# Routing weights of expert pairs 14 to 32 laid on the partitions by DMA through device memory

**Profiler page.** How to read it: one execution, slowest core, us unless ns; L and a number is a source line. 1 busy time by engine, 2 the same in 40 slices (tenths; PEclk the granted TensorE clock), 3 DMA queues, 4 the chain that set the end, 5 groups by cost and what they waited for, 6 DMA issues and landing times.

```text
span 219.3 us, 4959 instructions; the slowest of 8 cores (217.7 to 219.3 us)
## 1 busy us (share of the span) xinstructions
PE 197.7 (90%) x1869; PEld 151.4 (69%) x1869; DVE 171.1 (78%) x401; ACT 124.8 (57%) x298; POOL 62.1 (28%) x90
## 2 busy tenths in 40 slices
PE   0179999999899997999999999999898999999993
PEld 0135779885358474988888888886455759878781
DVE  2599739897857779969888789866888678798884
ACT  2566385444576165888887887644259212355472
POOL 4107069001051301435444343442131010352100
PEclk9999999999999999999999999999999999999999
DMA  6999799982004803998999970000000000000001
GB/s 145 193 199 197 162 279 288 319 300 79 0 0 124 214 4 79 269 305 259 294 325 290 321 208 36 1 3 0 0 0 0 3 0 4 0 3 0 0 3 48
DMA packets 14392, 27.15 MB, mean 124 GB/s; under 512 B 2528, under 2 KB 7456, under 8 KB 13856
## 3 DMA queue, kind: packets, MB, share of 16 engines
q1 hardware_dynamic: 14080, 25.78, 42.1%
q10 hardware_dynamic: 288, 1.05, 1.7%
HBM read 26.56 MB, written 0.26 MB: 122 GB/s over the span
## 4 chain that ended last, share of the span: by engine, by line
PE 61%; DVE 20%; ACT 5%; issue 4%; DMA 4%; POOL 3%; SPq 1%; POOLq 0%; DVEq 0%; ACTq 0%
PE PS L614 18%; PE PS L640 9%; PE PS L364 4%; DMA wreg<-l0w_dram 4%; PE PS L377 4%; PE PS L721 3%; PE PS L407 3%; PE PS L414 2%; PE PS L676 2%; PE PS L490 2%; PE PS L480 2%; PE PS L729 2%; PE PS L400 2%; PE PS L517 2%; DVE E L1252 2%
## 5 line engine op out<-in xcount | busy, mean ns | idle before, releaser
L614 PE MATMUL PS<-xT_hi,wreg 128*128 128x256 f16 x264 | 48.3, 273 | 0.0
L1206 POOL TENSOR_TENSOR hid<-hid 128x256 f16<-128x256 f32 x33 | 28.2, 856 | 46.6 <-ACT hid L811 46.6
L614 PE MATMUL PS<-xT_lo,wreg 128*128 128x256 f16 x132 | 36.0, 273 | 0.0
L1261 DVE SCALAR_TENSOR_TENSOR wreg<-stage,wreg 128x768 f16<-128x768 f32 x33 | 31.1, 949 | 0.0
L377 PE MATMUL PS<-zeros 128*128 128x512 bf16 x97 | 29.5, 393 | 0.0
L640 PE MATMUL PS<-wreg,hid 128*128 128x256 f16 x198 | 27.2, 273 | 0.9 <-ACT hid L811 0.5
L614 PEld LDWEIGHTS PS<-xT_hi,wreg 128*128 128x128 f16 x264 | 25.8, 98 | 3.1 <-issue 0.2
L811 ACT ACTIVATE wreg<-stage 128x768 f16<-128x768 f32 x33 | 27.3, 836 | 0.1
L811 ACT ACTIVATE hid<-hid 128x256 f16<-128x256 f32 (+1 forms) x41 | 16.2, 395 | 12.3 <-DVE hid L1548 11.4
L1543 DVE SCALAR_TENSOR_TENSOR hid<-PS,hid 128x256 f32<-128x256 f32 x33 | 13.9, 422 | 10.5 <-ACT hid L1020 10.3
L640 PEld LDWEIGHTS PS<-wreg,hid 128*128 128x128 f16 x198 | 19.0, 98 | 4.1 <-POOL hid L1206 1.0
(11 more groups left out here) (219 smaller groups left out, 399.7 us busy)
## 6 DMA issues: line engine op xcount, KB each, us to landing
stage<-experts_dram SPq DMA_DIRECT2D x33, 384.0 KB, 5.8
wreg<-ffn_w_dram SPq DMA_DIRECT2D x6, 384.0 KB, 6.0
wreg<-wq_dram SPq DMA_DIRECT2D x2, 1024.0 KB, 9.8
wreg<-woT_dram SPq DMA_DIRECT2D x2, 1024.0 KB, 15.9
wreg<-l0w_dram SPq DMA_DIRECT2D x4, 256.0 KB, 7.5
wreg<-wkcqT_dram SPq DMA_DIRECT2D x8, 128.0 KB, 4.6
kq<-picks_dram ACTq DMA_DIRECT2D x2, 512.0 KB, 5.5
wreg<-wqrT_dram SPq DMA_DIRECT2D x4, 192.0 KB, 6.5
```

The costliest lines, as they stand in the source:

```text
L614: last = pe.matmul(ps_gu[s][:, TOK * h:TOK * h + TOK], w16[:, w + off:w + off + P], xT[:, c], start=(k == 0), stop=(k == 5))
L1206: pool.tensor_tensor(b_lo[p % 2], b_h[p % 2], b_hi[p % 2], ALU.subtract).then_inc(S.h_lo, 1)
L1261: dve.scalar_tensor_tensor(w16[:, w + WCOLS:w + 2 * WCOLS], stage[:, p % STAGES], WSCALE, w16[:, w:w + WCOLS], ALU.mult, ALU.subtract).the ...
```

**Starting point.**

| what | value |
|---|---|
| median of 3 executions | 221.75 us (221.42 to 222.07) |
| the profiled execution's own time | 221.14 us |
| its span (slowest core) | 219.3 us (cores 217.7 to 219.3) |
| PE busy | 197.7 us, 90% |
| DVE busy | 171.1 us, 78% |
| ACT busy | 124.8 us, 57% |
| POOL busy | 62.1 us, 28% |
| bytes moved by DMA | 27.15 MB, mean 124 GB/s |

**Computes.**

```python
def _L0_ffn_ref(h, gate_w, gu_w, dp_w, sh_gate_w, sh_up_w, sh_down_w, sh_gate1_w):
    logits = x @ gate_w.T                                # 64 experts
    topv, topi = jax.lax.top_k(logits, TOP_K)            # 8
    rw = jax.nn.softmax(topv.astype(jnp.float32), axis=-1).astype(x.dtype)
    W = jnp.zeros((N, E), x.dtype).at[jnp.arange(N)[:, None], topi].set(rw)
    gu = jnp.einsum('nh,eih->nei', x, gu_w)
    gate, up = (gu[..., :I], gu[..., I:])
    inter = jax.nn.silu(gate) * up
    inter_w = inter * W[:, :, None]
    out = jnp.einsum('nei,ehi->nh', inter_w, dp_w)
    sh_inter = jax.nn.silu(x @ sh_gate_w.T) * (x @ sh_up_w.T)
    sh_out = sh_inter @ sh_down_w.T
    sh_g = jax.nn.sigmoid(x @ sh_gate1_w.T)
    out = out + sh_g * sh_out
```

**Patch.** For pairs 14 to 32 the routing matmul is gone. Instead, two 32-bit transposes after pair 1 put the 64 weights and the gate of each token in rows of PSUM, ScalarE copies the 65 rows to SBUF at pair 2 (`rows32`), and the load queue, after it has issued the load of pair 14, stores them in device memory (the gate's row twice in all). After the load of pair 15 it waits for the stores, and then after each load of pairs 15 to 19 issues up to four transfers that read two rows and write each of them on 64 partitions (`spread`, 128 KB each, 19 in all), in buffers that are free in the loop. VectorE multiplies by the spread in SBUF where it multiplied by PSUM; before pair 14 it waits for all 19. The second half of the table `picks` (512 KB) is no longer loaded.

```diff
@@ -44,6 +44,7 @@
 FCHUNKS = (2 * DC * FFN + FC * D) // WCOLS
 FFN_SLOT, STEP_SLOT = 5, 5 + FCHUNKS
 FFN_PAIR = 18
+SPREAD_FROM, SPREAD_AT, SPREAD_EACH = 14, 15, 4
 
 ROUNDING = [(what, c) for c in range(FCHUNKS) for what in ("exponent", "step", "add", "subtract", "test", "guard")]
 IN_FIRST = 2 * DC * FFN // WCOLS
@@ -266,6 +267,11 @@
 
         hid = [sb(f"hid{s}", [P, 1024])[:] for s in range(2)]
         hid.append(E[0])
+        spread = [(r, at) for r, lo, hi in ((kq[1], 0, 4), (PT_flat[0], 0, 4), (PT_flat[1], 0, 4), (E[0], 1, 4), (E[1], 1, 4)) for at in range(lo, hi)]
+        spread = [r[:, TOK * at:TOK * at + TOK] for r, at in spread]
+        spread += [opT[u][:, 2 * k:2 * k + 2].rearrange("p c q -> p (c q)") for u in TILE for k in range(2)]
+        rows32 = sb("rows32", [P, TOK])
+        rw_dram = nc.dram_tensor("rw_rows_dram", (NE, TOK), F32, kind="Internal").ap()
         b_sg = [r[:, 0:256] for r in hid]
         b_a = [r[:, 256:512] for r in hid]
         b_h = [r[:, 512:768] for r in hid]
@@ -347,6 +353,16 @@
                     c = FFN_LOAD[p]
                     sp.wait_ge(S.s2_done, FFN_SLOT + c + 1)
                     sp.dma_start(ffn_raw[c], ffn_w[:, c]).then_inc(ffn_loaded[c], 16)
+                if p == SPREAD_AT - 1:
+                    sp.wait_ge(S.rw_rows, 1)
+                    sp.dma_start(rw_dram[0:EXPERTS + 1], rows32[0:EXPERTS + 1]).then_inc(S.rw_stored, 16)
+                    sp.dma_start(rw_dram[EXPERTS + 1:NE], rows32[EXPERTS:EXPERTS + 1]).then_inc(S.rw_stored, 16)
+                if SPREAD_AT <= p:
+                    if p == SPREAD_AT:
+                        sp.wait_ge(S.rw_stored, 16 * 2)
+                    first = SPREAD_FROM + SPREAD_EACH * (p - SPREAD_AT)
+                    for q in range(first, min(first + SPREAD_EACH, PAIRS)):
+                        sp.dma_start(spread[q - SPREAD_FROM], rw_dram[2 * q:2 * q + 2].unsqueeze(1).broadcast_to([2, 64, TOK])).then_inc(S.rw_loaded, 16)
                 if p == L1_LOAD:
                     sp.wait_ge(S.a_done, TILES)
                     sp.dma_start(wproj_s, wproj).then_inc(S.l1_loaded, 16)
@@ -619,14 +635,7 @@
                 s = p % 2
                 if p >= 2:
                     pe.wait_ge(S.h32, p - 1)
-                if p < EXPERTS // 2:
-
-                    last = pe.matmul(ps_rw[s], pick[p // 16][:, P * (p % 16):P * (p % 16) + P], rwT[:], start=True, stop=True)
-                else:
-                    for u in TILE:
-                        for k in range(2):
-                            last = pe.matmul(ps_rw[s][:, P * u:P * u + P], rwt[u][:, 2 * EXPERTS + k:2 * EXPERTS + k + 1].broadcast_to([P, P]), ident_h[:],
-                                             start=(k == 0), stop=(k == 1))
+                last = pe.matmul(ps_rw[s], pick[p // 16][:, P * (p % 16):P * (p % 16) + P], rwT[:], start=True, stop=True)
                 last.then_inc(S.prod, 1)
 
             def expert_out(p):
@@ -650,13 +659,13 @@
                 pe.transpose(ps_rwT[u], rwt[u][:, 0:2 * EXPERTS], ident_h[:]).then_inc(S.m_rwT_ps, 1)
             keep_warm(WARM["gu"], 2)
             pe.wait_ge(S.m_rwT, TILES)
-            pe.wait_ge(S.picks, 16 * TILES)
+            pe.wait_ge(S.picks, 16)
             for p in range(2):
                 routing_in(p)
             for p in range(PAIRS):
                 if p and p + 2 < PAIRS:
                     expert_in(p + 2)
-                if p + 2 < PAIRS:
+                if p + 2 < SPREAD_FROM:
                     routing_in(p + 2)
                 expert_out(p)
                 if p == 1:
@@ -664,6 +673,8 @@
                     for u in TILE:
                         pe.wait_ge(S.l_kv, u + 1)
                         pe.transpose(ps_kv[u], rope[u], ident).then_inc(S.l_kvT_ps, 1)
+                    for u in TILE:
+                        pe.transpose(PS[0:EXPERTS + 1, 2, TOK + P * u:TOK + P * u + P], E[u][:, 128:128 + EXPERTS + 1], ident).then_inc(S.l_kvT_ps, 1)
 
 
             pe.wait_ge(S.l1_loaded, 16 * 4)
@@ -989,9 +1000,8 @@
             cross_copy(1, 1, 0)
             for h in range(2):
                 cross_exp(0, 1, h)
-            for u in TILE:
-                act.wait_ge(S.x_s_ps, count(1, u, 1))
-                act.dma_start(pick[u], picks[:, u]).then_inc(S.picks, 16)
+            act.wait_ge(S.x_s_ps, count(1, 0, 1))
+            act.dma_start(pick[0], picks[:, 0]).then_inc(S.picks, 16)
             for h in range(2):
                 cross_exp(1, 1, h)
             fold_in("xout")
@@ -1052,10 +1062,13 @@
                             for j in range(2):
                                 last = copy(kvd[u][64 * j:64 * j + 64, 0, b, 64 * j:64 * j + 64], ps_kv[u][64 * j:64 * j + 64, 64 * b:64 * b + 64])
                         last.then_inc(S.l_keys, 1)
+                if p == 2:
+                    act.wait_ge(S.l_kvT_ps, 2 * TILES)
+                    copy(rows32[0:EXPERTS + 1], PS[0:EXPERTS + 1, 2, TOK:2 * TOK]).then_inc(S.rw_rows, 1)
                 if p == 5:
                     act.wait_ge(S.vbc_zero, TILES)
                     for u in TILE:
-                        ones_channel(vbc[u], HD).then_inc(S.v_ones, 1)
+                        ones_channel(vbc[u], HD)
 
 
             act.preload_act_table(ACT.Exp)
@@ -1542,10 +1555,13 @@
                     dve.wait_ge(S.h32, p - 1)
                 r.step(s, dve.scalar_tensor_tensor(b_a[s], ps_gu[p % GU][:, TOK:2 * TOK], 1.0 / WSCALE, b_sg[s], ALU.mult, ALU.mult))
                 r.mine(s)
-                dve.wait_ge(S.prod, p + 1)
+                if p < SPREAD_FROM:
+                    dve.wait_ge(S.prod, p + 1)
+                if p == SPREAD_FROM:
+                    dve.wait_ge(S.rw_loaded, 16 * (PAIRS - SPREAD_FROM))
                 if p >= 2:
                     dve.wait_ge(S.h_lo, p - 1)
-                dve.tensor_tensor(b_h[s], ps_rw[s], b_a[s], ALU.mult).then_inc(S.h32, 1)
+                dve.tensor_tensor(b_h[s], ps_rw[s] if p < SPREAD_FROM else spread[p - SPREAD_FROM], b_a[s], ALU.mult).then_inc(S.h32, 1)
                 if p + AHEAD < PAIRS:
                     split_lo(p + AHEAD)
                 if p >= PAIRS - AHEAD:
...
```

More of the change, by code:

```diff
@@ L82 @@
 x_loaded ctx_loaded const_loaded mask_loaded router_loaded l1_loaded
-pool_init consts_ready prep sums_ps tern_ready v_ones
+pool_init consts_ready prep sums_ps tern_ready
 k_ctx k_ctx_ps k_ctxT k_x0 k_x1 k_vbx a_xr
@@ L89 @@
 m_var m_rstd m_xn m_xT_ps m_xT m_hi m_lg_ps m_negmax m_exp m_row m_rwT_ps m_rwT m_lo
-picks w_hi w_lo gu_ps sg prod h32 h_hi h_lo s2_done b_done
+picks rw_rows rw_stored rw_loaded w_hi w_lo gu_ps sg prod h32 h_hi h_lo s2_done b_done
 p_4_ps p_4 p_5_ps p_5 p_t_ps p_t f_ready
-l_rope l_kv l_kvT_ps l_kvT l_keys l_vals kvd_zero vbc_zero
+l_rope l_kv l_kvT_ps l_keys l_vals kvd_zero vbc_zero
 l_q_ps l_q l_s_ps l_sub l_exp l_sum l_p l_pt_ps l_pt l_cT_ps l_cT l_o_ps l_done
```

**Effect.** The kernel now needs 25.4% more time.

The kernel became much slower: 277.27 us (276.53 to 278.59) against 221.58 us before, a ratio of 1.2536 (95% interval 1.249 to 1.2583), or 55.7 us more. The prediction was 221.2 us with a range of 219.2 to 224.6.

The account below looks back on a forecast made before the run. The prediction took TensorE to set the time in the loop over pairs, at 2.08 us a pair. From 221.75 us it took 2.1 saved and added a 1.6 us stand: 221.2 us, range 219.2 to 224.6.

Parts of the forecast that it names:

- The saving: TensorE's path in the loop: routing matmuls gone from 18 pairs and the last pair, two transposes added, 2.0 to 2.2 us saved.
- VectorE's price: VectorE's multiplication in the loop: taking its other operand from SBUF costs the same 0.42 us.
- The stores: Load queue after pair 14's load: two stores near 92 us, behind loads landing in 5.7 us; queue stands until about 99.
- The spreads' rate: Transfers after the stores: 4.5 MB at 304 GB/s take 15 us, last spread landing near 114 to 117 us.
- The expert loads behind the spreads: Load queue: four expert loads, 1.6 MB, counted in the 4.5 MB; their lateness given no time in the likeliest sum.
- worst case: 1 KB packets move more slowly than 3 KB ones, expert loads come late: TensorE stands about 5 us, 224.6 us total.
- The size of the stand: TensorE at pair 14, waiting for the spreads: stands once for 1 to 3 us, likeliest 1.6 us.

**Why the prediction was wrong.**

**The main cause.** The change wrote each spread of a pair's routing weights as a transfer whose outermost dimension is 2 (two rows, each copied to 64 partitions), and such a transfer ran on 2 of the core's 16 DMA engines: the DMA share was 0.13 and the rate 45 GB/s while spreads ran alone, where expert loads had moved 304 GB/s. With spreads of sixteen outer rows, their bytes and packets the same (only the stores grew, to eight copies of each row), the kernel took 231.72 us instead of 277.27, so this shape cost 45.6 of the 55.7 us. With four outer rows the share was 0.27, the rate 92 GB/s and the kernel's time 249.34 us; with an outer 2 but 128 different source rows the time stayed at 275.63 us, so it isn't the repeated reading.

The Trainium skill, in "DMA: Bandwidth & Descriptors", section "Rules for kernel authors", states this rule: an outermost dimension of size c below 16 confines a DMA to at most c engines. The traces agree, with 0.13 of the engines busy for c = 2 and 0.27 for c = 4.

**Step by step:**

- *The saving.* The prediction had 2.0 to 2.2 us saved on TensorE's path by the routing matmuls that are gone. This held. With the stores and spreads left out the kernel took 219.88 us, against 221.83 for the kernel before measured beside it: 1.95 us less, at 1.97 us a pair instead of 2.08.
- *VectorE's price.* The multiplication was to cost the same from SBUF as from PSUM. It did: 0.42 us before, 0.42 to 0.45 after.
- *The stores.* The queue was to wait until about 99 us for the stores to land; it issued the first spread at 100.66. This held closely. The wait also holds up the expert loads behind it: with spreads of sixteen rows the kernel took 231.72 us, and 228.9 when the wait was also left out (the spreads then read expert weights), so the wait was worth 2.8 us there, with stores that wrote each row eight times.
- *The spreads' rate: the step that failed.* The prediction priced the spreads at the 304 GB/s that the profile showed for expert loads and had the last one land near 114 to 117 us. That rate belongs to transfers of 128 rows that use all engines. With 64 packets of about 44 ns in a row on each of two engines a spread takes 2.8 us, and 19 take 53 us; the last one landed at 171.2 us. The expert loads suffered too, as each has a share on the same two engines: ScalarE waited for them four times, 46.5 us in all (partly the same time as VectorE's wait for the last spread).
- *The expert loads behind the spreads: a term left at nothing.* The forecast had VectorE wait once, for the spreads; late expert loads appeared only in its worst case. Four of these loads stand in the queue behind the wait for the stores and behind spreads. In the kernel after, ScalarE got the weights of pair 16 at 118.70 us in place of 106.51, and three such waits, 34.0 us, were over before VectorE's wait of 24.6 us began. With sixteen rows and no wait for the stores three waits of this kind still made 5.2 us, ahead of one of 4.9 us for the spreads.
- *The size of the stand.* TensorE was to stand 1 to 3 us, once. Even with all sixteen engines in use and no wait for the stores, the kernel took 9.0 us more than without transfers (228.9 against 219.88 us). With the spreads among them the engines, fully busy, moved 235 to 254 GB/s and not 304; at 245 GB/s the 4.5 MB that the prediction counted (spreads, four expert loads and a chunk of another network) take 18 us and not 15, so the rate explains a part and the late loads another. The prediction's worst case had named a lower rate with 1 KB packets and late expert loads, which fits this part, and given them about 5 us.

The parts add up: 45.6 us for the number of engines, 2.8 us for the wait for the stores and 9.0 us for the transfers at full width, less the 1.95 us that were saved, make 55.5 us of the 55.7 measured. They are differences between successive variants, so the sum closes by itself. Set against the kernel before as measured beside each variant (221.44 to 221.83 us), the three costs are 45.8, 2.4 and 9.4 us. In another order of undoing they might share differently, and the last two are measured with the larger stores.

**What stays open.** With each spread written as two transfers of one row each, an outer dimension of 64, the kernel took 240.65 us, 8.9 us more than with sixteen rows. It has twice as many issues of 0.58 us in front of the expert loads (that of pair 17 was issued at 112.89 us, with sixteen rows at 109.14), and at the start its spreads came at the rate of their issue (111 GB/s at a share of 0.33, 64 KB each 0.58 us); that this accounts for all of the difference was not tried. Nor is it shown why full engines move less with the spreads among the transfers: their packets are a third as long as those of the expert loads, but packet length alone was not varied. How much of the 9.0 us comes from the lower rate and how much from the order in the queue was not separated either: no run issued the expert loads ahead of the spreads.

**What to carry to other kernels.**

Before a transfer is priced by the rate that a window shows for others, look at the outermost dimension of its access pattern: here a broadcast of two rows left 14 of 16 engines mostly idle, and what came later in the queue paid too, as it had a share on the engines that were held up. In the profile this looked like an engine waiting for a DMA while the DMA share was low, and the share, 0.13 or 0.27, named the number of engines, 2 or 4 of 16. And a transfer in front of a stream that feeds the bottleneck is priced by its time on full engines, its issue and the loads that it makes late, not only by the slack of the one that uses it: here 1.95 us of saved matmuls stood against 9.0 us in the best variant tried.

**What the runs showed of the hardware.**

- The issue of one spread that uses all sixteen engines took about 0.58 us on the queue, for 64 packets (one row) as for 128 (sixteen rows). An expert load of 384 KB took 0.33 us at the median in the kernel before, but 0.57 us between such spreads, so the shape of the transfer alone does not set it.
- Storing 65 KB in device memory and reading it back in the next transfer cost 7.3 us from the store's issue to the issue of the first read, beside expert loads under way.
- From about 110 to 172 us of the kernel after, TensorE mostly stood, waiting for late expert loads and spreads. Its granted clock fell to 0.50 there, the lower of its two levels, and the first work after this wait ran at it. The chain of the kernel after (start us, us, what) has the 12 matmuls of a pair at 2.56 us in place of 1.31:

```profile
172.25 1.56 PE PS L649 x6
173.81 2.56 PE PS L630 x12
176.37 1.28 PE PS L649 x6
177.65 1.69 PE PS L630 x12
179.34 0.66 PE PS L649 x6
```

By these rows the fall costs about 3.2 us here, an estimate (0.90 + 1.25 + 0.62 + 0.38 us over rows of 0.66 and 1.31 us), on top of the wait; some of the short bursts between the waits also ran at it (0.50 to 0.54 at 120 to 124 and 132 to 136 us).
